# The second half of P is transposed last in SP's step, behind x, o and h

## The chip, the core and the metric

The kernel runs on one core of a Trainium2 chip. The metric is device time in microseconds (us) of one execution. The engines are TensorE (PE; PEld is its weight load), VectorE (DVE), ScalarE (ACT), GpSimd (POOL) and SyncE (SP), which here issues nearly all DMAs, the transposing ones too.

## The reference

A layer of cross-attention and a gated FFN with inputs quantised to FP4 in blocks of 16, on x of 4 x 2048 rows of 512, with 77 context rows per batch, 16 heads of 32 and an inner width of 1408:

```python
def _L0_ffn_ref(x, w_gate, w_up, w_down):
    gate = fp4_linear(x, w_gate)
    y = fp4_linear(x, w_up)
    h = jax.nn.silu(gate) * y
    return fp4_linear(h, w_down)
x = x + _L0_xattn_ref(_layernorm(x), ctx, ctx, mask, Wq, bq, Wk, bk, Wv, bv, Wo, bo)
x = x + _L0_ffn_ref(_layernorm(x), w_gate, w_up, w_down)
```

`_L0_xattn_ref` is softmax(q k^T / sqrt(32), masked) v per head, and then the output projection; `fp4_linear` rounds its two operands to FP4 before the product.

## The kernel before

The 8192 rows are 64 tiles of 128, 16 to a batch. All weights stay in SBUF, each as a high and a low 16-bit half, and so does what is multiplied by them: a value is split into two halves, and the halves are transposed by a DMA from SBUF to SBUF. The five transposes of a step are, with their sources and destinations:

- xn, the normed input of the attention (`halves` to `t_room`, `normed_transposed`);
- P, the probabilities, in two halves of eight heads, pair 0 and pair 1 (`p_h` to `ph_room`, `probabilities(n, 0)` and `probabilities(n, 1)`); they are called P0 and P1 below;
- x, the quantised input of the FFN (`halves` to `t_room`, `xq_transposed`);
- o, the attention's output ahead of its projection (`halves` to `t_room`, `o_transposed`);
- h, the FFN's quantised inner row (`h_room` to `ph_room`, `h_transposed`).

Every engine runs a program of its own in an order written out by hand, and they meet at semaphores. The main loop is a software pipeline: one step works on seven tiles, each at another stage. `e, d, f, a, b, n, m` stand for tiles s-2 to s+4: down product of e, quantisation of h of d, gate and up products of f, projection and second norm of a, weighted values of b, scores and exponentials of n, first norm of m. SP's step is written in terms of n alone, so that there a is n-2, b is n-1 and d is n-4.

PE's step: queries of n, clearing of the score banks, gate/up chunk 0 of f (it waits for x's transpose), scores of n (they wait for the low half of q, DVE L1405 into `t_room`), projection of a, down product of e (waits for h's transpose), gate/up chunk 1, weighted values of b (L861, wait for P0 and P1), gate/up chunks 2 and 3.

ACT's step, in order: high half of q, mask, first norm, code of h (L1064), silu of chunk 0, exponentials and the casts of P0 (L1163, L1169), second norm (L1204), silu of chunk 1, code of x, high cast of P1, high half of o (L1200), silu of chunk 2, high half of x (L1221), second cast of P1 (L1169), high half of h (L1212), silu of chunk 3.

DVE's step: statistics and scales of h, low half of q, division of h (L1494), low half of xn, row maxima of the scores, residual (L1669, waits for the projection), second norm's statistics, then h's rounding, P0's low half, the output tile, x's scales and division, the normalised o, x's rounding, P1's low half, o's low half (L1405), x's low half (L1410 into `halves`), h's low half (L1410 into `h_room`).

SP issues in program order, and each issue is preceded by its waits (`after`). P1's issue waits for its two casts, `p1_lo` of DVE and `p1_again` of ACT; x's for `xq_lo` of DVE; o's for `o_lo`; h's for `h_lo`. In the first step of batches 1 to 3, SP also loads the new values (`load_values`, L347 to L350) and waits for them (`v_loaded`) ahead of P1. PE's weighted values wait for the two halves of P alone, so they rely on that order. After the loop comes a drain for the last tiles, which begins on PE with the weighted values of the last tile.

Of the kernel before, what the change touches and what calls it, by code (L numbers as in the profile page):

```python
# [73 lines left out]
def xattn_fp4_ffn_kernel(nc, x, ctx, mask, wq, bq, wk, bk, wv, bv, wo, bo, w_gate, w_up, w_down, out):  # L74
# [11 lines left out]
    V_LOADS = 64  # L86
# [28 lines left out]
    with ExitStack() as es:  # L115
# [186 lines left out]
        def existing(t):  # L302
            return t if not isinstance(t, int) or 0 <= t < TILES else None
# [16 lines left out]
        def _(sp):  # L320
# [16 lines left out]
            def load_keys(b):  # L337

                sp.dma_start(k_cur[:].rearrange("p s g k -> p (s g k)"),
                             k_scratch[bass.ds(b, 1)].rearrange("a p w -> (a p) w")).then_inc(k_loaded, 16)  # L340
# [53 lines left out]
            def after(semaphore, value):  # L394

                if not isinstance(value, int) or value > 0:
                    sp.wait_ge(semaphore, value)
                    sp.sem_inc(waits_passed, 1)
# [4 lines left out]
            def transposed(dst, halves, loaded):  # L403

                sp.dma_start_transpose(dst, halves).then_inc(loaded, 16)  # L405

            def load_x1(e):
                after(out_ready, e)
                after(x1_stored, 16 * e + 16)
                sp.dma_start(x1_cur[:], one(x1_scratch, e)).then_inc(x1_loaded, 16)  # L410

            def load_x(t):
                after(xn_ready, t)
                sp.dma_start(x_in, one(x_t, t)).then_inc(x_loaded, 16)

            def store_x1(a):
                after(x1_done, a + 1)
                sp.dma_start(one(x1_scratch, a), x1_new[:]).then_inc(x1_stored, 16)

            def probabilities(n, pair):  # L420
                after(p_lo[pair], n + 1)
                after(p_again[pair], n + 1)
                after(pv_done, 2 * n)
                transposed(pT[:, pair].rearrange("p s h t -> p (s h) t"),
                           p_h[:, pair].rearrange("p s w -> p (s w)"), pT_loaded[pair])

            def load_mask(t, j):
                after(mask_ready, t)
                sp.dma_start(mask_raw[:], one(mask_t, j)).then_inc(mask_loaded, 16)

            def normed_transposed(m):
                after(xn_lo, m + 1)
                after(q_ps, m)
                transposed(xnT.rearrange("p s k t -> p (s k) t"), xn_h.rearrange("p s d -> p (s d)"), xnT_loaded)
# [17 lines left out]
            def store_out(e):  # L452
                after(out_ready, e + 1)
                sp.dma_start(one(out_t, e), out_sb).then_inc(out_stored, 16)

            def h_transposed(d):
                after(h_lo, d + 1)
                after(down_done, d)
                transposed(hT.rearrange("p s k t -> p (s k) t"), h_h.rearrange("p s w -> p (s w)"), hT_loaded)
# [4 lines left out]
            def load_residual(t):  # L464
                after(x1_done, t)
                sp.dma_start(xb, one(x_t, t)).then_inc(xr_loaded, 16)

            def step(n, j, values=None, keys=None):
                e, d, f, a, b, m = (existing(n + ahead) for ahead in (-5, -4, -3, -2, -1, 1))
                n = existing(n)  # L470
                if e is not None:
                    load_x1(e)
                if m is not None:
                    if existing(m + 1) is not None:
                        load_x(m + 1)
                    normed_transposed(m)
                if keys is not None:
                    after(s_ps, GH * n + GH)
                    load_keys(keys)
                if n is not None and existing(n + 1) is not None:  # L480
                    if keys is not None:
                        after(k_loaded, 16 * (keys + 1))
                    load_mask(n + 1, j + 1 if keys is None else 0)
                if a is not None:
                    store_x1(a)
                    if existing(a + 1) is not None:
                        load_residual(a + 1)
                if e is not None:
                    store_out(e)
                if values is not None:  # L490
                    after(pv_done, 2 * n)
                    load_values(values)
                if n is not None:
                    probabilities(n, 0)
                    if values is not None:
                        after(v_loaded, V_LOADS * (values + 1))
                    probabilities(n, 1)
                if a is not None:
                    xq_transposed(a)
                if b is not None:  # L500
                    o_transposed(b)
                if d is not None:
                    h_transposed(d)

            gate_up_rows(1)
            load_x(1)
# [40 lines left out]
            def last_of_batch(b):  # L547
                step(b * TPB + TPB - 1, TPB - 1, keys=b + 1)
# [1433 lines left out]
```

## Time and profile before

| | us |
|---|---|
| median of 3 runs | 1728.05 (1726.54 to 1732.21) |
| the profiled execution, its own time | 1724.17 |
| its span, first to last instruction | 1722.4 |
| mean granted TensorE clock | 0.964 |

The page's first part gives the busy time of each engine as a share of the span, and its fourth the chain of work that ended last, by engine and by line. A step of the main loop is one tile's worth of time; its length is read from the starts of an instruction that occurs once in it. For the loop that is ACT's second norm, L1204.

### The profile page before, as it was taken

How to read it: one execution, taken by the hardware profiler on the slowest of the kernel's cores; microseconds unless marked ns; L12 is line 12 of the kernel's file. 1: busy time of each engine (PE TensorE's matmuls, PEld its weight loads, DVE VectorE, ACT ScalarE, POOL GpSimd, SP SyncE). 2: the span in 40 equal slices, each digit the busy share in tenths (PEclk: the TensorE clock that was granted, in tenths of full speed). 3: DMA queues.
4: the chain of work that ended last, by engine and by line, in shares of the span. 5: the costliest groups of instructions: out<-in, count | busy, mean ns of one | idle time of the engine just before them, and what ended most of it. 6: DMA issues, size and time to landing. Idle time of an engine off the chain costs nothing.

```text
span 1722.4 us, 43867 instructions
## 1 busy us (share of the span) xinstructions
PE 1459.7 (85%) x15235; PEld 935.4 (54%) x15300; DVE 1482.7 (86%) x2436; ACT 1274.9 (74%) x2415; POOL 430.5 (25%) x635
## 2 busy tenths in 40 slices
PE   3655788889888998889988898888988889888886
PEld 2344555555555555555555555555555555555543
DVE  5788698898989898898989889899889998988865
ACT  4666677778777887778877887777877778777732
POOL 5232222222212222222222222222222222222120
PEclk7876899999999999999999999999999999999999
DMA  7545577776777677776777667777677766777633
GB/s 254 185 123 126 113 167 174 157 157 159 169 166 159 156 165 163 168 159 156 167 167 154 159 158 166 174 157 156 163 170 174 157 156 159 165 173 159 138 88 93
DMA packets 718018, 272.71 MB, mean 158 GB/s; under 512 B 667578, under 2 KB 669526, under 8 KB 717982
## 3 DMA queue, kind: packets, MB, share of 16 engines
q1 hardware_dynamic: 716814, 272.06, 68.5%
q10 hardware_dynamic: 1168, 0.20, 0.1%
q8 instruction: 19, 0.31, 0.1%
q14 instruction: 17, 0.14, 0.0%
HBM read 73.75 MB, written 34.86 MB: 63 GB/s over the span
## 4 chain that ended last, share of the span: by engine, by line
PE 58%; DMA 16%; SPq 8%; DVE 7%; ACT 6%; issue 4%; ACTq 0%; POOL 0%; DVEq 0%; POOLq 0%
PE psum L776 27%; PE psum L850 26%; DMA t_room<-halves 13%; SPq L405 7%; PE psum L861 3%; ACT halves L1221 2%; ACT p_h L1169 2%; PE psum L891 2%; DVE h_room L1494 1%; DMA raw<-in_L_ffn_w_down_dram 1%; DVE psum L1458 1%; DMA ph_room<-h_room 1%; DMA raw<-in_L_ffn_w_up_dram 1%; ACT silu_g L1140 1%; DVE wguT L1414 0%
## 5 line engine op out<-in xcount | busy, mean ns | idle before, releaser
L850 PE MATMUL psum<-wguT,t_room 128*128 128x352 f16 x4096 | 650.8, 315 | 150.0 <-DMA t_room<-halves 134.7
L850 PEld LDWEIGHTS psum<-wguT,t_room 128*128 128x128 f16 x4096 | 393.7, 98 | 376.0 <-issue 140.0
L776 PE MATMUL psum<-wdT,ph_room 128*128 128x512 f16 x1408 | 317.7, 382 | 8.4 <-DVE io_room L1684 4.2
L1146 ACT ACTIVATE probs<-psum,neg_max 128x77 f32<-128x77 f32 x1024 | 234.0, 350 | 5.5 <-DVE neg_max L1653 4.7
L776 PEld LDWEIGHTS psum<-wdT,ph_room 128*128 128x128 f16 x1408 | 138.2, 98 | 177.4 <-issue 9.3
L685 POOL TENSOR_TENSOR io_room<-io_room,bo_all 128x512 f32<-128x512 f32 x64 | 82.5, 1290 | 584.5 <-DVE h_room L1647 558.5
L776 PE MATMUL psum<-t_room,wqT 128*128 128x128 bf16 x3072 | 197.7, 221 | 0.0
L776 PEld LDWEIGHTS psum<-t_room,wqT 128*128 128x128 bf16 x3072 | 187.2, 99 | 3.1
L776 PE MATMUL psum<-woT,t_room 128*128 128x512 bf16 x704 | 166.4, 386 | 15.8 <-issue 9.9
L1140 ACT ACTIVATE silu_g<-psum,w_back 128x352 f32<-128x352 f32 x256 | 139.8, 546 | 36.8 <-PE psum L850 35.9
L675 POOL TENSOR_SCALAR ln_shift<-ln_mean_var,ln_rstd 128x1 f32<-128x1 f32 x128 | 158.2, 1236 | 12.6
L1064 ACT ACTIVATE h_code<-h_room 128x1408 f16<-128x1408 bf16 (+2 forms) x94 | 107.6, 1151 | 62.4 <-DVE h_room L1494 62.2
L1647 DVE TENSOR_TENSOR h_room<-psum,silu_g 128x352 f32<-128x352 f32 x256 | 132.8, 519 | 15.7 <-ACT silu_g L1140 15.4
L671 POOL TENSOR_TENSOR ln_var_eps<-ln_mean_var,eps 128x1 f32<-128x1 f32 x128 | 24.8, 194 | 468.7 <-DVE ln_mean_var L1677 410.0
L1410 DVE SCALAR_TENSOR_TENSOR h_room<-h_room 128x1408 f16<-128x1408 f16 x64 | 104.0, 1625 | 41.2 <-ACT h_room L1212 41.2
L1186 ACT ACTIVATE io_room<-io_room,ln_shift,ln_rstd 128x512 f32<-128x512 f32 x64 | 52.2, 816 | 99.2 <-POOL ln_shift L675 99.2
L1175 ACT CAST t_room<-psum 128x512 bf16<-128x512 f32 x64 | 37.4, 584 | 117.2 <-PE psum L776 117.2
L776 PEld LDWEIGHTS psum<-woT,t_room 128*128 128x128 bf16 x768 | 71.0, 99 | 88.6 <-issue 9.3
L1505 DVE TENSOR_TENSOR h_room<-h_code,h_sc 128x1408 f32<-128x1408 f16 x64 | 104.0, 1625 | 6.8 <-DVE h_code L1501 0.5
L1669 DVE TENSOR_TENSOR x_new<-psum,io_room 128x512 f32<-128x512 f32 x64 | 44.3, 691 | 73.1 <-PE psum L776 69.6
L1405 DVE TENSOR_TENSOR p_h<-probs,p_h 128x624 bf16<-128x624 f32 x128 | 103.6, 809 | 1.6 <-ACT p_h L1163 1.6
L1653 DVE TENSOR_REDUCE neg_max<-psum 128x8 f32<-128x616 f32 x128 | 96.3, 793 | 8.4 <-PE psum L891 8.4
(135 smaller groups left out, 2356.6 us busy)
## 6 DMA issues: line engine op xcount, KB each, us to landing
io_room<-in_x_dram SPq DMA_DIRECT2D x128, 256.0 KB, 2.8
x_scratch<-x_new SPq DMA_DIRECT2D x64, 256.0 KB, 2.1
x_cur<-x_scratch SPq DMA_DIRECT2D x64, 256.0 KB, 2.7
out_dram<-io_room SPq DMA_DIRECT2D x64, 256.0 KB, 2.0
t_room<-halves SPq DMA_TRANSPOSE x192, 3.5
raw<-in_L_ffn_w_down_dram SPq DMA_DIRECT2D x4, 704.0 KB, 6.5
raw<-in_L_ffn_w_gate_dram SPq DMA_DIRECT2D x11, 256.0 KB, 2.6
raw<-in_L_ffn_w_up_dram SPq DMA_DIRECT2D x11, 256.0 KB, 2.9
```

What stands on the lines that cost most here:

```text
L405: sp.dma_start_transpose(dst, halves).then_inc(loaded, 16)
L675: own.did(pool.tensor_scalar(shift, mean_var[:, 0:1], rstd, -1.0, ALU.mult, ALU.mult), done, value)
L776: ins = pe.matmul(dst, left(i), right(j), start=first and n == 0, stop=last and n == len(terms) - 1)
L850: ins = pe.matmul(ps[:, 0:CW], left[:, i, kc, :], wguT[:, which, j, kc, cols], start=(kc == 0 and i == HI), stop=(kc == KC - 1 and i == LO))
L1064: act.activation(dst, truncated(val), ACT.Copy, scale=CODE_SCALE).then_inc(done, 1)
L1140: act.activation(silu_g[:, c % 2, :], gate_ps[c][:, 0:CW], ACT.Silu, scale=w_back[:, GATE_UP:GATE_UP + 1]).then_inc(silu_done, 1)
L1146: ins = act.activation(probs[:, h, 0:KEYS], score_ps[:, r, g, :], ACT.Exp, bias=neg_max[:, h:h + 1])
L1405: return own.did(dve.tensor_tensor(dst, ps, high, ALU.subtract), signal, value)
L1410: return own.did(dve.scalar_tensor_tensor(dst, high, 1.0 - SPLIT, whole, ALU.mult, ALU.add), signal, value)
L1505: step_of(job, dve.tensor_tensor(blocks(job.res), blocks(job.code), spread(job.sc, row, job.nb), ALU.mult), job.done)
L1647: own.did(dve.tensor_tensor(h[:, c * CW:(c + 1) * CW], up_ps[c][:, 0:CW], silu_g[:, c % 2, :], ALU.mult), h_done, f * CHUNKS + (c + 1))
L1653: own.did(dve.tensor_reduce(neg_max[:].rearrange("p (g r) -> p r g", r=GH)[:, ranks, :], score_ps[:, ranks, :, :], AX_X, ALU.max, negate=T ...
```

## The change

In SP's step, the issue of P1 is moved from behind P0 to the end, behind x, o and h. The wait for the new values moves with it, so it still stands ahead of P1. The prologue and the drain's own lines, which are written out separately, keep their order; the steps in front of the drain, those of the last tiles included, have the new one.

```diff
                 if n is not None:
                     probabilities(n, 0)
-                    if values is not None:
-                        after(v_loaded, V_LOADS * (values + 1))
-                    probabilities(n, 1)
                 if a is not None:
                     xq_transposed(a)
                 if b is not None:
                     o_transposed(b)
                 if d is not None:
                     h_transposed(d)
+                if n is not None:
+                    if values is not None:
+                        after(v_loaded, V_LOADS * (values + 1))
+                    probabilities(n, 1)
```

SP's queue at the end of a step in the loop of the first batch, before; `p_h` is P, `halves` first x and then o, `h_room` is h:

```order
126 L405 DMA_TRANSPOSE ph_room<-p_h 128x16x128 [waits pv_done]
127 L405 DMA_TRANSPOSE ph_room<-p_h 128x16x128 [waits p1_lo,p1_again,pv_done]
128 L397 REGISTER_ALU [waits xq_lo]
129 L405 DMA_TRANSPOSE t_room<-halves 128x8x128 [waits gu_ps]
130 L405 DMA_TRANSPOSE t_room<-halves 128x8x128 [waits o_lo,o_ps]
131 L397 REGISTER_ALU
132 L405 DMA_TRANSPOSE ph_room<-h_room 128x22x128 [waits h_lo,down_done]
```

The same place with the change:

```order
126 L405 DMA_TRANSPOSE ph_room<-p_h 128x16x128 [waits pv_done]
127 L397 REGISTER_ALU [waits xq_lo]
128 L405 DMA_TRANSPOSE t_room<-halves 128x8x128 [waits gu_ps]
129 L405 DMA_TRANSPOSE t_room<-halves 128x8x128 [waits o_lo,o_ps]
130 L397 REGISTER_ALU
131 L405 DMA_TRANSPOSE ph_room<-h_room 128x22x128 [waits h_lo,down_done]
132 L405 DMA_TRANSPOSE ph_room<-p_h 128x16x128 [waits p1_lo,p1_again,pv_done]
```

P1 went from second to last of the five; between x, o and h nothing moved.

The last step ahead of the drain, which issues P of the last tile, before:

```order
293 L405 DMA_TRANSPOSE ph_room<-p_h 128x16x128 [waits p0_lo,p0_again,pv_done]
294 L405 DMA_TRANSPOSE ph_room<-p_h 128x16x128 [waits p1_lo,p1_again,pv_done]
295 L405 DMA_TRANSPOSE t_room<-halves 128x8x128 [waits xq_lo,gu_ps]
296 L405 DMA_TRANSPOSE t_room<-halves 128x8x128 [waits o_lo,o_ps]
297 L405 DMA_TRANSPOSE ph_room<-h_room 128x22x128 [waits h_lo,down_done]
```

and with the change:

```order
293 L405 DMA_TRANSPOSE ph_room<-p_h 128x16x128 [waits p0_lo,p0_again,pv_done]
294 L405 DMA_TRANSPOSE t_room<-halves 128x8x128 [waits xq_lo,gu_ps]
295 L405 DMA_TRANSPOSE t_room<-halves 128x8x128 [waits o_lo,o_ps]
296 L405 DMA_TRANSPOSE ph_room<-h_room 128x22x128 [waits h_lo,down_done]
297 L405 DMA_TRANSPOSE ph_room<-p_h 128x16x128 [waits p1_lo,p1_again,pv_done]
```

Here, too, P1 of the last tile now stands behind h.

## Rows read from the trace of the kernel before

**Rows 1.** The page: busy time by engine, and the chain's shares by engine.
```profile
PE 1459.7 (85%) x15235; PEld 935.4 (54%) x15300; DVE 1482.7 (86%) x2436; ACT 1274.9 (74%) x2415; POOL 430.5 (25%) x635
...
PE 58%; DMA 16%; SPq 8%; DVE 7%; ACT 6%; issue 4%; ACTq 0%; POOL 0%; DVEq 0%; POOLq 0%
```

**Rows 2.** Waits: engine, line, waited for; us in total, times, longest.
```profile
PE psum L850 <- DMA t_room<-halves: 134.7, 61, 3.8
...
DVE x_new L1669 <- PE psum L776: 69.6, 60, 2.8
```

**Rows 3.** Chain that ended last, one loop step: start, us, what.
```profile
935.20 0.62 ACT halves L1221
935.82 0.60 ACT p_h L1169
...
936.58 1.91 SPq L405
...
938.74 3.44 DMA t_room<-halves
...
955.23 0.80 PE psum L861 x32
```

**Rows 4.** Timeline of that step: start, us, engine, line; in brackets the idle time before.
```profile
929.67 0.81 ACT L1204 ACTIVATE q_room<-x_new,ln_shift,ln_rstd 128x512 f32<-128x512 f32 x1
...
934.75 0.55 ACT L1140 ACTIVATE silu_g<-psum,w_back 128x352 f32<-128x352 f32 x1 [0.16 <-PE psum L850]
...
936.46 0.68 DVE L1410 SCALAR_TENSOR_TENSOR halves<-halves,q_room 128x512 f16<-128x512 f16 x1
...
941.98 2.86 SPq L405 DMA_TRANSPOSE ph_room<-h_room  x1
...
942.30 2.56 PE L850 MATMUL psum<-wguT,t_room 128*128 128x352 f16 x16 [2.04 <-DMA t_room<-halves]
...
943.15 0.63 DVE L1405 TENSOR_TENSOR t_room<-psum,t_room 128x512 bf16<-128x512 f32 x1
943.69 1.61 DVE L1494 SCALAR_TENSOR_TENSOR h_room<-h_room,h_sc 128x1408 f32<-128x1408 f32 x1
...
945.34 1.38 ACT L1064 ACTIVATE h_code<-h_room 128x1408 f16<-128x1408 bf16 x1 [0.51 <-DVE h_room L1494]
...
948.30 0.69 DVE L1669 TENSOR_TENSOR x_new<-psum,io_room 128x512 f32<-128x512 f32 x1 [0.98 <-PE psum L776]
...
952.65 0.72 ACT L1169 CAST p_h<-probs 128x616 bf16<-128x616 f32 x1
...
953.39 0.81 ACT L1204 ACTIVATE q_room<-x_new,ln_shift,ln_rstd 128x512 f32<-128x512 f32 x1
```

**Rows 5.** The page, DMA issues: count and median us from issue to landing.
```profile
t_room<-halves SPq DMA_TRANSPOSE x192, 3.5
...
ph_room<-p_h SPq DMA_TRANSPOSE x128, 4.4
...
ph_room<-h_room SPq DMA_TRANSPOSE x64, 4.5
```

**Rows 6.** Timeline, ACT's second norm: first and last start of 57 steps.
```profile
230.16 0.84 ACT L1204 ACTIVATE q_room<-x_new,ln_shift,ln_rstd 128x512 f32<-128x512 f32 x1
...
1598.22 0.81 ACT L1204 ACTIVATE q_room<-x_new,ln_shift,ln_rstd 128x512 f32<-128x512 f32 x1
```

**Rows 7.** Timeline, PE where batch 2 begins.
```profile
893.10 4.24 PE L850 MATMUL psum<-wguT,t_room 128*128 128x352 f16 x16 [3.76 <-DMA t_room<-halves]
```

**Rows 8.** Timeline at the start of the drain, DVE and PE.
```profile
1630.18 1.63 DVE L1410 SCALAR_TENSOR_TENSOR h_room<-h_room 128x1408 f16<-128x1408 f16 x1 [0.82 <-ACT h_room L1212]
...
1633.54 1.02 PE L861 MATMUL psum<-v_cur,ph_room 117*128 117x33 bf16 x32 [3.98 <-DMA ph_room<-p_h]
...
1638.13 3.86 PE L776 MATMUL psum<-woT,t_room 128*128 128x512 bf16 x11 [3.57 <-DMA t_room<-halves]
```

**Rows 9.** Chain of the same stretch, SP's issue of P1 of the last tile.
```profile
1629.03 1.92 SPq L405
```

## The prediction

> **What bounds the kernel now.** I read the page's busy shares first: DVE 86% and PE 85% [rows 1], so that no engine is full, and a wait that returns in every step must set the pace. The chain's shares name it: after PE's 58% come DMA with 16% and SP's queue with 8% [rows 1]. The waits say which DMA: PE stands 134.7 us, 61 times, ahead of L850 for the transpose of `halves`, which is x ahead of gate/up chunk 0 [rows 2]. The chain of one step shows what lies ahead of x: silu of chunk 2 ends on ACT, x's high half (0.62 us), P1's second cast (0.60), SP's issue of P1 (1.91), and only then x's issue at 938.74 and its landing 3.44 later [rows 3]. PE resumes at 942.30 after 2.04 us of idling [rows 4]. Yet x was ready for SP long before: its low half ends on DVE at 936.46 + 0.68 = 937.14 [rows 4]. SP couldn't take it, because P1 stood ahead.
>
> What the reader should look at next is how much of this the other engines let PE keep. For that I follow a step around on ACT and DVE. From ACT's second norm at 929.67 to the next at 953.39 it is 23.72 us [rows 4].
>
> **The change, part by part.**
>
> *x goes out earlier.* SP now waits for x's low half alone. From the end of P1's second cast (935.82 + 0.60 = 936.42) to P1's issue at 936.58 SP took 0.16 [rows 3]; with the same lag x goes out at 937.14 + 0.18, that is 937.32, against 938.74: 1.42 us earlier. With the landing of before (3.44) and PE's 0.12 behind it, chunk 0 starts at 940.88. It takes 2.56 and ends at 943.44. Scores then wait for the low half of q, which DVE ends at 943.15 + 0.63 = 943.78 [rows 4] and which hangs on DVE's own order. So the scores start near 943.9, where they started at 944.86, just behind the chunk's end (942.30 + 2.56). PE is **0.95 us** earlier from there on, not 1.42. The residual on DVE, which waits 0.98 for the projection [rows 2, 4], comes 0.95 earlier too, at 947.35.
>
> *What that is worth in a step.* One might book these 0.95 us as the gain. But there is a loop that does not pass through PE. DVE ends the division of h at 943.69 + 1.61 = 945.30. ACT starts h's code at 945.34, and then works without any idle time in the timeline through silu 0, a table load, the sixteen exponentials and two casts, up to 952.65 + 0.72 = 953.37; the second norm starts at 953.39 [rows 4]. It is ACT's own order that holds it, hardly POOL or the residual. That half takes 8.09. The other half, from the second norm at 929.67 over DVE's scaling of x and its division of the next h to 945.30, takes 15.63, and DVE is busy in it but for waits on ACT. Sum 23.72. In this loop only one wait is PE's: silu of chunk 2 at 934.75, which idled 0.16 for gate/up chunk 2 [rows 4]. With PE 0.95 earlier it goes. The loop is then 23.56; ACT's instructions overlap by up to 0.1 where nothing is waited for, so its lower bound is 23.46, and its upper one 23.72 if the 0.16 comes back as another wait. I take **23.55**, by the row that has the wait as its only slack.
>
> Over 57 steps the second norm moved from 230.16 to 1598.22, 1368.06 us or 24.00 a step [rows 6]. That is above 23.72 for two reasons: in most steps x's landing is a little slower than in the one shown (median 3.5 [rows 5]), and where a batch begins PE waited longer. At 57 x 23.55 = 1342.4 the gain is **25.7 us**; between the bounds 23.46 and 23.72 it is 30.8 to 16.0.
>
> *The batch boundaries* lie in that sum. SP there issues four loads ahead of P0 and waits for them ahead of P1, so x was late by more, PE idled 3.76, and the following chunk took 4.24 instead of 2.56, as the granted clock was at its lower level after that idling [rows 4, 7]. With the change x no longer stands behind that wait. The 1.72 of idling and 1.68 of slow chunk make 3.4 us at most, once per such place; they are part of the 25.7, since I let these steps run at 23.55 as well.
>
> *o and h* go out behind x, earlier than before by the same 1.42 and then, for h, as soon as its low half is done. They cost nothing: from x's issue to h's at 941.98 it is 3.24 us [rows 3, 4], so h now goes out near 940.56, with 4.5 to landing [rows 5].
>
> *P1 goes last.* h's issue takes 2.86 [rows 4], so with 0.2 between issues P1 goes out near 943.6 instead of 936.58, and lands 4.4 later [rows 5], at 948.0. PE's weighted values stood at 955.23 [rows 3] and come 0.95 earlier, at 954.3. The margin is 6.3 us: work of PE hides it (scores, projection, down product, chunk 1). ACT's next write into P1's source comes later still. What SP does next (loads and stores of the next step) started behind h and now starts behind P1, near 943.8 + 1.9, less than 1 us later than before; SP waits long for its inputs there, so I cost it at nothing. If the cover were gone, every us would count once a step.
>
> *The drain.* There the cover is gone: the weighted values of the last tile come first on PE and waited 3.98 for P1 even before, starting at 1633.54 [rows 8], 4.5 behind its issue at 1629.03 [rows 9]. Now x goes out 0.74 behind the old issue of P1, as in the loop, h 3.24 behind x (its low half ends earlier, at 1630.18 + 1.63 = 1631.81 [rows 8]), and P1 3.06 behind h: 1636.1. With the 4.5 of before the weighted values start at 1640.6, 7.1 later. But then PE waited again, 3.57 for o, and started the projection at 1638.13 [rows 8]. Now o has landed by then; the projection starts 1.0 behind the weighted values, at 1641.6. So **3.5 us** are lost, as the rest of the drain follows that projection. Bounds: 0, if the drain's other waits swallow it, and 7.1, if o's wait isn't shortened.
>
> Sum: -25.7 + 3.5 = -22.2 us. Against the profiled execution's 1724.17 this gives 1702.0. The median of the runs is 3.9 above that execution, so the forecast is 1728.05 - 22.2 = **1706**.
>
> *A rule weighed against this.* DVE has the highest busy share, 86%, and the change leaves all its 2436 instructions as they are [rows 1]. The Trainium skill, Perfetto Trace Analysis, Identifying the Most-Contended Engine, says to find the engine with the highest occupancy and to optimise that one first; read strictly, a change that spares DVE nothing would give nothing. This trace speaks against the strict reading, since DVE itself idles for PE 69.6 us in all.
>
> **The rivals.**
>
> *A: the whole gain of PE.* If ACT's half of the loop gives way (its order lets a part run earlier that I took as fixed), DVE's own loop is next: 23.72 less its idle 0.98 is 22.74. Then 57 x 22.8 = 1300, a gain of 68, with the drain -64.5: 1664. For it speaks that DVE's wait for PE is real [rows 2]; against it, that ACT shows no gap in the 8.09 us.
>
> *B: no difference.* If x lands no earlier, since the 3.44 behind its issue grows as it goes out closer to other transposes, or DVE simply isn't freed (the rule above), the steps stay at 24.0, and only the drain is left: +3.5, 1732, which is within 0.3%. Against it: the issue of x was held by P1 alone, and landings of this transpose have a median of 3.5 in all its three uses [rows 5].
>
> *C: slower.* P1, now behind h in every step, lands after PE has reached the weighted values. The place is L861 in each step, the point from which it decides is 6.3 us of further delay, and each us beyond costs 57 us. If h's and P1's landing or the wait for h's low half stretched so that PE waited 0.5 us a step, against a step that is then no shorter than before, the time would be 1728 + 28 + 3.5 = 1760. Nothing in the rows comes near that margin.
>
> **How the numbers follow.** The forecast with its bounds (-30.8 to -16.0 and 0 to 7.1, and 3 us for the medians) has a chance of 0.78 and covers 1694 to 1722; A 0.08; B 0.09; C 0.05. The range is 1690 to 1720. A measurement of this kernel can tell about 0.3%, 5 us, from no change. Faster by more than that: 0.78 and A, 0.86. Within: 0.09. Slower: 0.05.
>
> **What would show it.** In the changed profile the starts of L1204 should be 23.5 to 23.6 apart, also where a batch begins; ACT's silu of chunk 2 should wait no more; PE's wait for x should shrink only to some 1.6 us, since PE arrives earlier itself, and about 0.4 should stand ahead of the scores for DVE; DVE's residual should wait no more, and what it was spared there return as a wait for ACT's second norm. No wait for P should appear in the loop, and one of some 10 us at the start of the drain. Steps of 22.8 would show A, of 24.0 B, and a wait at L861 in the loop C.

## The result, and the profile after

The changed kernel takes 1688.43 us (median of 4 runs, 1686.37 to 1689.31). The kernel before, run beside it on the same chip, took 1730.13 (4 runs, 1726.54 to 1735.21). The ratio is 0.9755, 95% interval 0.9726 to 0.9784: 2.4% faster, 41.7 us. The forecast was 1706, its range 1690 to 1720. The time lies below both; the direction was right, the size was not.

The profiled execution took 1687.9 us, with a span of 1686.1. The page of the changed kernel, busy time by engine and the chain's shares:

```profile
PE 1458.9 (87%) x15235; PEld 936.0 (56%) x15300; DVE 1488.0 (88%) x2436; ACT 1263.8 (75%) x2415; POOL 393.8 (23%) x635
...
DVE 37%; ACT 33%; issue 18%; DMA 4%; PE 3%; another core or an unknown queue 1%; DVEq 1%; ACTq 1%; SPq 1%; POOL 0%; POOLq 0%
```

The busy times of PE, DVE and ACT have barely moved (POOL's fell from 430.5 to 393.8), but the chain is another one. PE's 58% and DMA's 16% [rows 1] have become 3% and 4%; DVE and ACT now carry it. The chain of one step of the changed kernel (start, us, what) goes around by the loop that the prediction had followed, from a second norm over the scaling of x, o, h and the exponentials to the last cast:

```profile
905.68 0.72 ACT q_room L1205
906.42 0.70 DVE x_sc L1459
...
911.37 0.70 ACT p_h L1170
912.06 1.28 ACT h_room L1213
...
919.34 1.62 DVE h_room L1495
...
924.55 2.28 ACT probs L1147 x10
...
928.43 0.59 ACT p_h L1170
```

(All source lines behind SP's step stand one number higher than before: L1205 is the second norm that was L1204.) The waits of the changed kernel, with us in total, times and the longest, in answer to [rows 2]:

```profile
PE psum L851 <- DMA t_room<-halves: 78.5, 61, 1.9
...
DVE x_sc L1459 <- ACT q_room L1205: 44.7, 62, 1.4
...
ACT silu_g L1141 <- PE psum L851: 20.7, 10, 4.0
...
PE psum L892 <- DVE t_room L1406: 16.6, 56, 0.4
```

The wait of PE for x fell from 134.7 to 78.5, not to nothing. DVE's wait for the projection ahead of the residual, 69.6 before [rows 2], is gone from the list's top, and DVE waits for the second norm in its place. The timeline of one step of the changed kernel (start, us, engine, line; in brackets the idle time before), in answer to [rows 4]:

```profile
905.55 0.84 ACT L1205 ACTIVATE q_room<-x_new,ln_shift,ln_rstd 128x512 f32<-128x512 f32 x1
...
909.87 0.62 ACT L1201 CAST halves<-q_room 128x512 bf16<-128x512 f32 x1 [0.17 <-DVE q_room L1628]
...
910.40 0.55 ACT L1141 ACTIVATE silu_g<-psum,w_back 128x352 f32<-128x352 f32 x1
...
913.27 2.66 SPq L405 DMA_TRANSPOSE t_room<-halves  x2
...
916.18 2.92 SPq L405 DMA_TRANSPOSE ph_room<-h_room  x1
916.71 2.56 PE L851 MATMUL psum<-wguT,t_room 128*128 128x352 f16 x16 [1.30 <-DMA t_room<-halves]
...
919.34 1.61 DVE L1495 SCALAR_TENSOR_TENSOR h_room<-h_room,h_sc 128x1408 f32<-128x1408 f32 x1
919.36 1.92 SPq L405 DMA_TRANSPOSE ph_room<-p_h  x1
919.57 0.61 PE L892 MATMUL psum<-k_cur,t_room 32*128 32x77 bf16 x48 [0.30 <-DVE t_room L1406]
...
923.08 0.69 DVE L1670 TENSOR_TENSOR x_new<-psum,io_room 128x512 f32<-128x512 f32 x1
...
925.78 1.73 POOL L676 TENSOR_SCALAR ln_shift<-ln_mean_var,ln_rstd 128x1 f32<-128x1 f32 x1
...
928.31 0.72 ACT L1170 CAST p_h<-probs 128x616 bf16<-128x616 f32 x1
...
928.90 0.83 ACT L1205 ACTIVATE q_room<-x_new,ln_shift,ln_rstd 128x512 f32<-128x512 f32 x1
...
929.77 0.69 DVE L1459 TENSOR_REDUCE x_sc<-q_room 128x32 f32<-128x512 f32 x1 [0.70 <-ACT q_room L1205]
```

SP sends x first, o right behind it (both in the row at 913.27), then h, and P1 goes out at 919.36; PE needs it for the weighted values only at 929.85. One step is 23.35 us, and this is so throughout: the second norm of the same two tiles as in [rows 6] starts at

```profile
228.66 0.83 ACT L1205 ACTIVATE q_room<-x_new,ln_shift,ln_rstd 128x512 f32<-128x512 f32 x1
...
1559.26 0.83 ACT L1205 ACTIVATE q_room<-x_new,ln_shift,ln_rstd 128x512 f32<-128x512 f32 x1
```

which is 1330.60 us, or 23.344 a step, and apart from the first two none of the 57 steps lies outside 23.34 to 23.35. Before, they went from 23.7 to 24.0 (two were 24.16 and 24.27), with 26.95, 27.12 and 24.48 where a batch begins. These three are 23.34 and 23.35 now as well.

That splits the gain. The profiled spans differ by 1722.4 - 1686.1 = 36.3 us: 1.5 ahead of the first of these norms, 1368.06 - 1330.60 = 37.46 in the 57 steps, and behind the last one a loss: 1722.4 - 1598.22 = 124.18 before, 1686.1 - 1559.26 = 126.84 after, 2.66 us. The 1.5 can't be put down to the change: the very first second norm starts at 156.80 before and at 154.51 after, and between 154.2 and 157.6 in the kernels below that share the new order; the three steps behind it took 0.8 longer. The loss stands at the start of the drain, in the timeline of PE and SP:

```profile
1595.83 1.99 SPq L405 DMA_TRANSPOSE ph_room<-p_h  x1
1600.25 1.06 PE L862 MATMUL psum<-v_cur,ph_room 117*128 117x33 bf16 x32 [11.41 <-DMA ph_room<-p_h]
...
1601.54 3.95 PE L777 MATMUL psum<-woT,t_room 128*128 128x512 bf16 x11 [0.22 <-issue]
```

The wait for o ahead of the projection, 3.57 before [rows 8], is gone; that for P1 is 11.41 instead of 3.98.

### The profile page after: what moved, and what is told of

Read it like the earlier page. It is cut to its first block, busy times and chain, and to the rows that moved or that the text cites. A ratio compares the mean times of both kernels' runs of the same rounds, so it can differ in the third digit from the quotient of the medians.

```text
span 1686.1 us, 43867 instructions
## 1 busy us (share of the span) xinstructions
PE 1458.9 (87%) x15235; PEld 936.0 (56%) x15300; DVE 1488.0 (88%) x2436; ACT 1263.8 (75%) x2415; POOL 393.8 (23%) x635
## 4 chain that ended last, share of the span: by engine, by line
DVE 37%; ACT 33%; issue 18%; DMA 4%; PE 3%; another core or an unknown queue 1%; DVEq 1%; ACTq 1%; SPq 1%; POOL 0%; POOLq 0%
ACT probs L1147 12%; DVE h_room L1495 7%; DVE h_sc L1459 6%; ACT h_room L1213 5%; ACT p_h L1170 5%; ACT L1147 5%; DVE h_room L1648 4%; ACT silu_g L1141 3%; DVE h_sc L1491 3%; ACT q_room L1205 3%; DVE x_sc L1459 3%; DVE q_room L1628 3%; DVE ln_stats L1612 2%; PE psum L777 2%
## 5 line engine op out<-in xcount | busy, mean ns | idle before, releaser
L851 PE MATMUL psum<-wguT,t_room 128*128 128x352 f16 x4096 | 647.5, 314 | 94.5 <-DMA t_room<-halves 78.5
L1141 ACT ACTIVATE silu_g<-psum,w_back 128x352 f32<-128x352 f32 x256 | 139.7, 546 | 21.6 <-PE psum L851 20.7
L676 POOL TENSOR_SCALAR ln_shift<-ln_mean_var,ln_rstd 128x1 f32<-128x1 f32 x128 | 117.6, 919 | 12.6
L1495 DVE SCALAR_TENSOR_TENSOR h_room<-h_room,h_sc 128x1408 f32<-128x1408 f32 x64 | 103.2, 1612 | 0.1
L1459 DVE TENSOR_REDUCE h_sc<-h_room 128x88 f32<-128x1408 f32 x64 | 102.6, 1603 | 0.1
```

The lines of the kernel that those rows point to most:

```text
L676: own.did(pool.tensor_scalar(shift, mean_var[:, 0:1], rstd, -1.0, ALU.mult, ALU.mult), done, value)
L851: ins = pe.matmul(ps[:, 0:CW], left[:, i, kc, :], wguT[:, which, j, kc, cols], start=(kc == 0 and i == HI), stop=(kc == KC - 1 and i == LO))
L1141: act.activation(silu_g[:, c % 2, :], gate_ps[c][:, 0:CW], ACT.Silu, scale=w_back[:, GATE_UP:GATE_UP + 1]).then_inc(silu_done, 1)
L1459: step_of(job, dve.tensor_reduce(job.sc[:, 0, 0:job.nb], blocks(job.src), AX_X, ALU.max, apply_absolute_value=True))
L1495: step_of(job, dve.scalar_tensor_tensor(blocks(job.val), blocks(job.src), job.gain * TIES_DOWN, spread(job.sc, 2, job.nb), ALU.mult, ALU.m ...
```

## The experiments

All kernels but the sixth are told here as edits of the changed one. "Step" is the distance between two starts of ACT's second norm in the loop.

### 1 and 2: one copy more on ACT, in the loop or beside it

The theory: the loop over ACT and DVE sets the step. The same copy is put once where ACT has no slack, once behind the last silu, where it waits for PE anyway.

```
+        pad = sb("pad", [P, 2, 256])            # set to zero at the start
 ...
                 if d is not None:
                     h_codes(d)
+                if f is not None:
+                    act.copy(pad[:, 1], pad[:, 0])          # first kernel
 ...
                 if f is not None:
                     silu_chunk(f, 3)
+                    act.copy(pad[:, 1], pad[:, 0])          # second kernel
```

> The kernel after, with one copy of 128x256 added on ACT in each step, right behind h's code, between the division of h and the second norm. It should take some 0.4 us (the 128x512 cast takes 0.62 and the one of 128x352 0.55 in the trace of after). Theory: with x out of PE's way the step is set by a loop of ACT and DVE alone (23.35 us a step), and this stretch of ACT is on it. So each step grows by the whole instruction, some 60 x 0.35 to 0.4, and the time by 21 to 25 us over after. Rival 1 (PE still sets the pace): ACT has slack, the time grows by less than 5. Rival 2 (DVE by itself): the same, less than 5.

Measured: 1705.95 us (1704.76 to 1706.46), ratio 0.9879 (0.9852 to 0.9905) to before. The copy takes 0.39 in ACT's timeline:

```profile
930.58 0.39 ACT L1236 COPY pad<-pad 128x256 f32<-128x256 f32 x1
```

The steps are 23.63, which is 0.29 more, and the whole is 17.5 slower than the changed kernel. The next instruction of ACT, the silu of chunk 0, starts 0.30 behind the copy's start (930.88), so 0.30 and not 0.39 is what the copy takes from ACT's order, and that is what the step grows by. I had expected 0.35 to 0.4 a step and 21 to 25 us, which was too much.

> The same added copy, but as the last instruction of ACT's step, behind silu of chunk 3, where ACT in the trace of after idles 1.42 us for PE's queries and 2.04 for the first norm. Theory (a loop of ACT and DVE, of which this place is no part): no change, within 3 us of after. Rival (ACT is simply too full, any added work counts): as much as with the copy in the other place, 21 to 25 us.

Measured: 1688.83 us (1685.80 to 1690.66), ratio 0.9782 (0.9756 to 0.9808), steps 23.34: no change. So it is not ACT's busy time that counts but the place in the loop. Both runs speak for the loop.

### 3: P1 behind x alone

```
                     probabilities(n, 0)
                 if a is not None:
                     xq_transposed(a)
+                (P1 here, with its wait)
                 if b is not None:
                     o_transposed(b)
                 if d is not None:
                     h_transposed(d)
-                (P1 here, with its wait)
```

> SP sends P0, x, P1, o, h: only x passes P1. Theory: x alone was what mattered in the loop. o then goes out 1.9 later than in after and lands at about the time when PE wants it (PE's projection starts at 920.34 there, o would land near 920.2, h near 922.7 for a down product at 922.7), so PE slips a few tenths, which the 1.4 us of slack between the residual's chain and ACT's second norm take up: the step stays at 23.35. In the drain P1 of the last tile lands some 5 us earlier, so the time is 0 to 3 us below after. Rival (P1 has to stand last, since o and h are now late): the step grows by several tenths, 10 to 25 us over after.

Measured: 1697.72 us (1697.05 to 1699.91), ratio 0.9829 (0.9803 to 0.9855), 9 us over the changed kernel. The first steps take 24.7 to 25.0; later ones alternate between 23.35 and 23.6, 23.54 on average. My theory missed. With x early, PE reaches the projection before o has landed, and new waits for o and h stand there, in the waits of this kernel:

```profile
PE psum L777 <- DMA t_room<-halves: 36.9, 60, 1.9
...
PEld psum L777 <- DMA ph_room<-h_room: 34.2, 59, 2.2
```

From the division of h to the second norm it is 7.95 us in nearly all steps, as in the changed kernel; the other half of the step is 15.59 on average against 15.39. In the whole trace ACT waits for PE ahead of a silu 29 times, 31.7 us, against 10 times and 20.7 us. So PE's lateness most likely enters by the silus. Which of o and h brings it, this run doesn't separate.

So the edit is worth its whole gain only as a whole: x ahead of P1 brings some 29 us (1726.75 of the kernel before beside it less 1697.72), o and h ahead of P1 another 9.

### 4: the old order in the last step alone

```
+                early = d is not None and isinstance(n, int) and n == TILES - 1
                 (P0; if early: P1 here, else last)
```

> The kernel after, but in the last step ahead of the drain P1 goes out behind P0, as before. Theory: the drain then loses nothing to the change; the loop is as in after. The stretch behind the last full step should go from 126.8 back to about 124.2, the time 2 to 3.5 us below after. Rival (the drain's other waits hide P1): no difference, within 0.5 us in that stretch.

Measured: 1686.45 us (1685.35 to 1687.23), ratio 0.9762 (0.9737 to 0.9788). The last interval between second norms but one is 27.49 us, against 30.40 in the changed kernel and 27.14 before. Behind the same norm the span has 1685.4 - 1560.80 = 124.6 left, against 126.84. Of the 2.66 lost in the drain this order gives back 2.2.

### 5 and 6: less work for PE

If the loop is closed without PE, PE with less to do changes nothing in the changed kernel; before, it should help. In both kernels the last 3 of 11 blocks of the down product are left out.

```
-                for k in range(IC):
+                for k in range(IC - 3):
                     ins = split_product(down_ps, ...,
-                                        k == 0, k == IC - 1, PAIRS)
+                                        k == 0, k == IC - 4, PAIRS)
```

> The kernel after, with 8 of the 11 blocks of the down product (its last three are left out), so that PE has 6 matmuls, some 1.3 us, less in each step. Theory (a loop of ACT and DVE at 23.35 a step, which doesn't pass PE): the step stays at 23.35; only the drain gets shorter, by up to 5 us. Rival (PE still has a part in the pace): the step falls by some tenths up to 1.3 us, 15 us or more.

Measured: 1715.44 us (7 runs, 1712.05 to 1719.01), ratio 0.9933 (0.9914 to 0.9952). It is **slower** than the changed kernel by 27 us, with less work. Neither theory had that. Two steps of this kernel (us; busy time and count of PE, PEld, DVE, ACT and POOL; granted clock; DMA share; GB/s):

```profile
921.77:945.61 23.84, 22.00 (x230) 13.83 (x229) 21.56 (x35) 18.87 (x37) 5.95 (x9) 0.93 0.70 163
...
968.92:992.25 23.33, 20.73 (x235) 13.10 (x231) 21.55 (x35) 18.76 (x37) 5.31 (x9) 1.00 0.74 166
```

Where the granted clock is 1.00 the step is 23.33, the same as with the whole product; 13 of the 57 steps are so. In the slower one it is 0.93, as chunk 0 runs mostly at the lower of the clock's two levels, 1.2 GHz. PE's timeline of this kernel has it in the slower step and in the faster one:

```profile
932.90 4.06 PE L851 MATMUL psum<-wguT,t_room 128*128 128x352 f16 x16 [1.84 <-DMA t_room<-halves]
...
980.09 2.56 PE L851 MATMUL psum<-wguT,t_room 128*128 128x352 f16 x16 [2.07 <-DMA t_room<-halves]
```

The granted clock is 0.61 over the first of these chunks. The wait ahead of it does not tell the two cases apart: it is 1.84 before the slow chunk and 2.07 before the fast one, and in the kernel before, a wait of 2.04 was followed by 2.56 [rows 4]. What the run shows is that the lower clock came with less work in the step; what decides it in a given step stays open. The 4.06 for this chunk instead of 2.56 put PE back on the path: ACT's second norm now waits for POOL 46 times, 24.7 us, where the changed kernel has 2 times and 3.7. The undisturbed steps bear out that the loop doesn't pass through PE; the whole doesn't test it.

> The kernel before, with the same 8 of 11 blocks of the down product. Theory: there PE's loop (24.0 a step on average) was the bound and the loop of ACT and DVE was next, at 23.35. With PE 1.3 shorter the step should fall to 23.35, and not to 22.7, and the time come within some 3 us of the same cut in the kernel after. If the step came out near 23.55, as I had forecast for this loop, the missing 0.2 would be something that the changed SP order brings itself and not the loop.

Measured: 1785.65 us (1778.37 to 1794.89), ratio 1.0359 (1.0310 to 1.0408), 3.6% slower than before. The mean granted clock is 0.911, the steps are 24.97 on average, and PE waits about 3.3 for x. It is the same effect, and a larger one. As a test of the whole loop this run says nothing. It does show one half: from the second norm to the division its steps take 15.37, where the kernel before has 15.63 [rows 4] and the changed one 15.40. So with P1 in its old place, too, that half gets shorter once PE has less to do; the new order of SP isn't needed for it.

### 7: the second casts out of the loop

The changed kernel's chain passes over a second cast of P twice in a step (the rows at 911.37 and 928.43 above). If P goes last on SP anyway, both casts can go behind the last silu on ACT.

```
 ACT's step:
                     exponentials_second(n, range(2, GROUPS))
-                    probabilities_again(n, 0)
 ...
-                if n is not None:
-                    probabilities_again(n, 1)
                 if d is not None:
                     h_high(d)
                 if f is not None:
                     silu_chunk(f, 3)
+                if n is not None:
+                    probabilities_again(n, 0)
+                    probabilities_again(n, 1)
 SP's step: x, o, h, P0, P1
```

> A faster version, if the theory holds: the second casts of P0 and P1 leave their places on ACT and go behind silu of chunk 3, where ACT idles, and SP sends x, o, h, P0, P1. The first of them stands in ACT's stretch between h's division and the second norm (0.6 us from start to start), the second ahead of h's high half, for which DVE waits 0.33. Theory: the step falls by 0.6 + 0.33 to about 22.4 and the time by some 50 us below after, to 1637. Rival 1 (the residual's path over POOL holds the second norm at once): it falls by 0.33 only, 19 us. Rival 2 (P0 and P1 both come too late for the weighted values, or SP's loads of the next step do): no gain, or a loss.

Measured: 1634.01 us (1631.61 to 1634.75), ratio 0.9458 (0.9429 to 0.9487): 54 us under the changed kernel, 5.4% under before. The steps are 22.31, against the 22.4 expected. The timeline of one step of this kernel:

```profile
922.69 0.82 ACT L1205 ACTIVATE q_room<-x_new,ln_shift,ln_rstd 128x512 f32<-128x512 f32 x1
...
930.52 1.30 ACT L1170 CAST p_h<-probs 128x616 bf16<-128x616 f32 x2
...
936.04 1.61 DVE L1495 SCALAR_TENSOR_TENSOR h_room<-h_room,h_sc 128x1408 f32<-128x1408 f32 x1
...
936.63 4.49 SPq L405 DMA_TRANSPOSE ph_room<-p_h  x2
...
945.00 0.83 ACT L1205 ACTIVATE q_room<-x_new,ln_shift,ln_rstd 128x512 f32<-128x512 f32 x1
```

The half of the loop from the division's end (936.04 + 1.61 = 937.65) to the second norm is 7.35, where the changed kernel has 928.90 - 920.95 = 7.95; the other half is 14.96 against 15.40. The first of these lost 0.60, which is all that its cast took (0.59 from start to start, 928.31 to 928.90); the other lost 0.44 of the 0.59 of its cast (911.37 to 911.96). In this step DVE is busy for 21.47 of 22.31 us, so the next bound is near. P0 and P1 still arrive in time in the loop; in the drain they don't (PE waits 14.09 for them, and the last interval but one is 33.36).

### 8: the new order at the batch boundaries alone

```
                 if n is not None and values is None:
                     (P1 where it stood, ahead of x)
                 (x, o, h)
+                if values is not None:
+                    (P1 here, with its wait)
```

> The new order of SP in the three steps that load a batch's values alone; all others send P1 behind P0 as before. Theory: the three long steps of before (26.95, 27.12 and 24.48) come down to a common one, 7 us in all, and the others stay at 23.85. The time is some 7 us below before. Rival (those steps are long for the loads themselves, not for x behind P1's wait): no gain.

Measured: 1721.06 us (10 runs, 1718.13 to 1727.28), ratio 0.9966 (0.9950 to 0.9982), 6 us under the 1727.43 of the kernel before beside it. The three steps go from 26.95, 27.12 and 24.48 to 23.56, 23.57 and 23.57; six steps elsewhere take 24.9 to 25.7, which the trace of before has not, and the others stay near 23.87. So the boundaries were worth about 8 of the 37 us in the loop (78.55 - 70.70), and the other 54 steps the rest.

### 9 and 10: POOL made later

These two test what the forecast took for ACT's own order. Before, POOL's shift for the second norm took, in POOL's timeline of the kernel before,

```profile
951.00 2.36 POOL L675 TENSOR_SCALAR ln_shift<-ln_mean_var,ln_rstd 128x1 f32<-128x1 f32 x1
```

and ended at 953.36; ACT's last cast ended at 953.37 and the norm started at 953.39 [rows 4]. The norm's row carries no idle time, so nothing there names POOL. The waits of the kernel before, over all its steps, do:

```profile
ACT q_room L1204 <- POOL ln_shift L675: 17.1, 43, 3.8
```

In each of the loop's steps of that trace, and not only in these 43, the norm starts 0.03 or 0.04 behind the end of POOL's shift. The step that the forecast read is one of the shortest, and the cast's end covered the wait there.

```
                 if a is not None:
+                    pool.wait_ge(ln2_stats, a + 1)
+                    own.did(pool.tensor_tensor(pad[:], bo_all[:], bo_all[:], ALU.add))   # once, or twice
+                    own.after()
                     second_rstd(a)
```

> The changed kernel with one addition of 128x512 into a buffer that nothing reads, on POOL, ahead of the inverse root for the second norm. The addition of the same size that POOL makes in each step (L686, 915.61) takes 1.27 us. In the changed kernel POOL's shift ends at 927.51, and ACT's cast at 928.9 (the second norm starts 928.90): a gap of about 1.4. Theory (the second norm starts when the later of the two, POOL's shift and ACT's cast, has ended; before the change both ended within 0.01 us of each other, 953.36 and 953.37, so that POOL held part of the loop there, which the forecast took for ACT's own order): 1.27 fits into the gap but for the last 0.1, steps of 23.35 to 23.5, time 1688 to 1698. Rival (POOL's shift has no part in when the norm starts): 23.35, 1688, here too. What would speak against both: steps over 23.8.

Measured: 1689.70 us (1685.16 to 1691.26), ratio 0.9752 (0.9731 to 0.9774), steps 23.34. The rows of POOL and ACT in this kernel's timeline:

```profile
932.17 0.35 POOL L677 TENSOR_SCALAR ln_shift<-ln_mean_var,ln_rstd 128x1 f32<-128x1 f32 x1
```
```profile
932.02 0.72 ACT L1174 CAST p_h<-probs 128x616 bf16<-128x616 f32 x1
932.61 0.84 ACT L1209 ACTIVATE q_room<-x_new,ln_shift,ln_rstd 128x512 f32<-128x512 f32 x1
```

POOL ends at 932.52, 0.09 ahead of the norm, and the norm follows the start of the last cast by 0.59. That is the distance in the changed kernel too (928.31 to 928.90). This run alone doesn't separate the two theories.

> The same with two such additions, 2.54 us, of which the gap of 1.4 hides about 1.3. Theory: the second norm waits for POOL in the records and each step grows by 1.0 to 1.3 us, to 24.3 to 24.6 us, or 1745 to 1765 us in all. Rival (the place of POOL's shift decides nothing, ACT's order alone does): 23.35 and 1688. A third outcome: the second norm starts late by 1.1, and less of it reaches the step, if PE or DVE and not ACT set the period: then the steps are under 24.2.

Measured: 1783.90 us (1783.08 to 1785.75), ratio 1.0309 (1.0290 to 1.0328), above the 1745 to 1765 of the theory. POOL and ACT in the timeline:

```profile
928.39 0.27 POOL L677 TENSOR_SCALAR ln_shift<-ln_mean_var,ln_rstd 128x1 f32<-128x1 f32 x1
```
```profile
926.86 0.72 ACT L1176 CAST p_h<-probs 128x616 bf16<-128x616 f32 x1
928.69 0.81 ACT L1211 ACTIVATE q_room<-x_new,ln_shift,ln_rstd 128x512 f32<-128x512 f32 x1 [1.11 <-POOL ln_shift L677]
```

Here POOL holds the norm, which starts 0.03 behind POOL's end. Without POOL it would have started at 926.86 + 0.59 = 927.45; it is 1.24 late, and most steps are 24.55, which is 1.20 more. So whatever POOL is late goes into the step in full, and the rival is out. DVE is not the reason: beside the additions some of its instructions take longer, and it is busy for 22.70 us of this step where the changed kernel has 21.57, but in experiment 9 it is 22.06 and the step stays, and here DVE idles 0.99 for the norm:

```profile
929.54 0.69 DVE L1465 TENSOR_REDUCE x_sc<-q_room 128x32 f32<-128x512 f32 x1 [0.99 <-ACT q_room L1211]
```

Every third or fourth step is 25.7 to 26.1, and that was not expected. Two steps of this kernel (columns as above), and PE's chunk 0 in each:

```profile
803.16:827.70 24.54, 21.76 (x239) 13.74 (x237) 22.69 (x34) 18.87 (x37) 7.72 (x12) 1.00 0.71 158
827.70:853.48 25.78, 23.31 (x240) 14.27 (x237) 22.79 (x34) 18.87 (x36) 7.72 (x12) 0.93 0.66 150
```
```profile
814.30 2.56 PE L857 MATMUL psum<-wguT,t_room 128*128 128x352 f16 x16 [2.06 <-DMA t_room<-halves]
...
838.82 4.13 PE L857 MATMUL psum<-wguT,t_room 128*128 128x352 f16 x16 [2.04 <-DMA t_room<-halves]
```

PE idles longer for x than in the changed kernel, about 2.05 instead of 1.3, as the whole step is longer. Behind the same idle time the chunk takes 2.56 in most steps and 3.6 to 4.2 in the long ones (granted clock 0.60 over the one shown). What picks the step stays open here too.

### 11: the late casts, with a mended last step

```
 in the last step alone:
   ACT: the second casts where they stood
   SP:  x, o, P0, P1, h
```

> The kernel with both second casts behind the last silu and SP's order x, o, h, P0, P1, but in the last step alone ACT's casts stand where they stood, and SP sends x, o, P0, P1, h. With the late casts everywhere the last interval between second norms is 33.36 us, where the kernel before has 27.14 and the changed one with the old order in its last step 27.49. Theory: the last tile's weighted values wait less, interval 63 falls by 3 to 6 us, the step with the casts in ACT's way costs about 1 of it, and the time falls from 1634.0 to 1629 to 1632. Rival (the end is set by the down products behind h, which is now sent last): no change or slower, 1634 to 1637.

Measured: 1631.27 us (1628.89 to 1632.29), ratio 0.9420 (0.9403 to 0.9439) to before, the fastest of all. The last interval but one is 30.78 instead of 33.36, and the time is 2.7 lower than in experiment 7. Their runs overlap by little (1631.61 to 1634.75 there, 1628.89 to 1632.29 here), so the 2.6 us in the intervals are the better evidence.

## Why the prediction missed, point by point

**The step that failed** is the size of the loop: "I take 23.55", with a lower bound of 23.46. It measured 23.344. What made it wrong is the sentence "It is ACT's own order that holds it, hardly POOL or the residual": in the kernel before, POOL's shift held the second norm in every step of the loop, and through it PE's delay. The difference of 0.206 over 57 steps is 11.7 us. The rest of the miss is small: the sum made 1702.0 for the profiled execution, and it took 1687.9. Of these 14.1 us, 11.7 are the loop's size, 1.5 stand ahead of the stretch and can't be put down to the change (see above), and 0.8 are the drain. The last 3.4 of the 17.6 between 1706 and 1688.4 are the offset of 3.9 between profiled execution and median: I carried it over, but the changed kernel's is 0.5. The runs of before scatter (1721.59 to 1736.91 over all that were made beside the others). Part of that is likely x's landing, which then stood on the path in each step: but for the three batch boundaries, PE's wait for x went from 2.04 to 2.59 and the half of the step behind the division with it, from 8.09 to 8.65. Whether that also differs from run to run was not tested.

The forecast read its loop from one step of 23.72. The 0.37 between that step and the 23.35 of after have two parts, and each was undersized.

- *From the division to the second norm*, 8.09 before and 7.95 after. The prediction said that ACT's own order holds the norm, "hardly POOL or the residual". This was wrong. In the step shown, the norm stood 0.03 behind POOL's end and 0.74 behind the start of the last cast; after, it stands 0.59 behind the cast and 1.39 behind POOL. Experiment 10 gives 0.03 as the distance where POOL holds it and experiment 9 and the changed kernel 0.59 as that where ACT does. So PE's delay did pass through the residual and POOL to ACT, hidden in that step as POOL and the cast ended at once. There it was worth 0.14; on average over the 57 steps this half was 8.37 before and is 7.95 now. Part of it is the shift's own length. It takes 2.36 in nearly every step before and ends 0.05 behind DVE's low half of P0; now it takes 1.73 or 1.36 and ends in a gap in which DVE waits for ACT's cast:

```profile
952.51 0.80 DVE L1405 TENSOR_TENSOR p_h<-probs,p_h 128x624 bf16<-128x624 f32 x1
...
927.59 0.81 DVE L1406 TENSOR_TENSOR p_h<-probs,p_h 128x624 bf16<-128x624 f32 x1 [0.22 <-ACT p_h L1164]
```

(The first row is the kernel before, the second the changed one.) In both kernels POOL starts this shift 2.70 behind the residual's start (948.30 and 951.00; 923.08 and 925.78), so with 1.73 it would have ended at 952.73 before and the cast would have held the norm. That DVE's next instruction lengthens POOL's shift is read from these rows; no run varied it alone.

- *From the second norm to the division*, 15.63 before and 15.40 after. The silu of chunk 2 started 0.78 behind the start of o's high half [rows 4 has the silu at 934.75; the cast of o started at 933.97], and now 0.53 behind (909.87, 910.40). That is 0.25, not the 0.16 in the brackets. Where nothing is waited for, two instructions of ACT overlap by some 0.1 (909.87 + 0.62 against 910.40), and that comes back as well. The average of this half went from 15.63 to 15.39.

The prediction used the overlap of 0.1 as a bound, once. With both parts its own step gives 23.72 - 0.14 - 0.25 = 23.33. Over all 57 steps the gain of 37.46 us splits into 13.5 from the second norm to the division and 24.0 from there to the next norm, the half in which the forecast had left PE no part.

One small slip: the lag behind P1's cast is given as 0.16 and then used as 0.18, which makes x 0.02 late in the sum and changes nothing. And the page's 3.5 for this transpose [rows 5] is one median over its three uses together, not one for each.

**What held.**

- The bound: PE waited for x, x for SP, SP for P1. PE now resumes 3.68 behind the end of x's low half, where it was 5.33 before (medians). P1 behind x but ahead of o and h keeps 29 us of the gain and gives back 9 (experiment 3).
- The loop as the next bound. A copy on ACT inside it costs 0.29 of its 0.39, outside it nothing (experiments 1, 2); without the casts the loop is 1.04 shorter (7). The step got 0.37 shorter than the one shown, not the 0.95 that PE gained. Rival A, the whole gain of PE with steps of 22.8, is out: ACT's order had to be changed as well for such steps (7).
- PE waits: 1.30 for x where 1.6 was forecast, 0.30 ahead of the scores where 0.4 was.
- The batch boundaries run like all other steps.
- P1 last costs nothing in the loop: no row of the waits in the loop has PE waiting for it. Rival C never came near. Rival B neither: the page's median for this transpose, over its three uses, is 3.4 now where it was 3.5 [rows 5].
- The drain: 2.66 lost where 3.5 was forecast, with a wait of 11.41 where some 10 was, and nearly all of it recovered by experiment 4.

**The rule weighed.** DVE has the highest busy share, before and after, 1482.7 and 1488.0 us, and neither its instructions nor their time was cut; yet the kernel is 2.4% faster, and by moving ACT's instructions 5.8%. The rule of the Trainium skill (Perfetto Trace Analysis, Identifying the Most-Contended Engine), to optimise the engine with the highest occupancy first, leads to neither edit if it is read as cutting that engine's work. Read as asking what DVE waits for, it leads to PE by the 69.6 us of [rows 2]. At 21.47 busy of 22.31 us in a step (experiment 7) DVE is close to being the right place at last.

## What to carry to other kernels

When the wait that sets the pace goes, follow one step around on the other engines and look for the next closed loop; its length, not the wait removed, tells the gain. Size it from distances between starts, in steps where no wait stood, over more than one of them, and count every input of each instruction on it. An engine can be held by a releaser and show no idle time, as where POOL's shift and ACT's cast ended 0.01 us apart; the waits summed over the whole trace, and the distance from the start of the instruction before, showed it. A copy that no one waits for until late belongs behind the last instruction of the loop, not in it.

## What had not been expected of the hardware

- Less work for PE made the kernel slower. With 3 of 11 down blocks left out, the mean granted clock fell from 0.966 to 0.918, and 44 of 57 steps took 23.8 to 24.3 us instead of 23.3, with a chunk 0 of 4.06 instead of 2.56 in the one shown (in the old order the clock was 0.911, and the time 3.6% above that with the whole product). Padding on POOL did the same in every third or fourth step (4.13 us for the chunk, mean clock 0.948). The length of PE's wait ahead of the chunk doesn't tell when: 1.84 and 2.04 stood ahead of slow ones, 2.04 to 2.07 ahead of fast ones. With the slow chunk PE is busy for 22.00 us of the step, more than the 21.59 of the changed kernel with its whole product; with the fast one for 20.73.
- Once the loop of ACT and DVE set the step, the steps were alike to 0.01 us, while PE resumed between 3.57 and 4.02 behind x's low half. The runs of the changed kernel spread over 2.9 us where those of before spread over 8.7; but experiment 9, with the same even steps, spread over 6.1, so four runs say little on that.
- An instruction of POOL can have its length from what DVE does beside it: the same shift of 128x1 took 2.36 us in the kernel before, where DVE's instructions stood back to back, 1.73 in the changed one and 0.27 in experiment 10. It goes the other way too: with POOL's two additions beside it, DVE is busy for 22.70 us of a step instead of 21.57.
